# A pre-norm decoder layer: front batch by batch in plain fp32, scores of opposite row halves interleaved, written-out orders

**Trace summary.** The page is one execution under the profiler, slowest core; times in us unless marked ns, Lnnn a source line. Parts: engine busy times, 40 slices in busy tenths (PEclk is TensorE's granted clock), DMA queues, the critical chain, the costliest instruction groups (busy, mean ns, idle before and its releaser), DMA issues.

```text
span 153.1 us, 3449 instructions; the slowest of 8 cores (149.1 to 153.1 us)
## 1 busy us (share of the span) xinstructions
PE 136.5 (89%) x1360; PEld 95.5 (62%) x1365; DVE 100.6 (66%) x244; ACT 93.8 (61%) x181; POOL 75.3 (49%) x83
## 2 busy tenths in 40 slices
PE   6519926999999999999999999999999999778983
PEld 2217826886666688677677777786767657445551
DVE  2765028485548875657938937645884799989862
ACT  2225603334569877768895568455577486889960
POOL 1156905300655864547557474452543876725330
PEclk9995997899999999999999999999999999999999
DMA  4999665970000489000000800000000000000112
GB/s 132 253 265 228 94 186 87 294 316 11 4 0 2 141 137 137 4 0 4 2 0 4 268 6 4 0 4 0 0 2 4 0 0 4 0 0 0 41 34 69
DMA packets 8656, 10.49 MB, mean 68 GB/s; under 512 B 1312, under 2 KB 7456, under 8 KB 8512
## 3 DMA queue, kind: packets, MB, share of 16 engines
q1 hardware_dynamic: 7680, 9.41, 24.3%
q10 hardware_dynamic: 960, 0.85, 2.2%
HBM read 9.21 MB, written 1.05 MB: 67 GB/s over the span
## 4 chain that ended last, share of the span: by engine, by line
PE 72%; DMA 8%; DVE 6%; SPq 5%; ACT 5%; issue 3%; DVEq 0%; ACTq 0%
PE bank L377 8%; DMA nan_col<-in_mask_t 8%; PE bank L442 7%; PE bank L438 7%; PE bank L406 6%; PE bank L479 5%; PE bank L409 4%; PE bank L412 3%; PE bank L366 3%; PE bank L430 3%; PE bank L505 3%; PE bank L545 2%; PE bank L432 2%; PE bank L435 2%; PE bank L460 2%
## 5 line engine op out<-in xcount | busy, mean ns | idle before, releaser
L1243 POOL TENSOR_TENSOR p_lo<-p_full,p_hi 128x512 f16<-128x512 f32 x32 | 37.5, 1172 | 44.4 <-ACT p_full L718 44.4
L716 ACT ACTIVATE p_hi<-bank 128x512 f16<-128x512 f32 x32 | 19.1, 597 | 22.6 <-PE bank L442 22.3
L940 DVE TENSOR_REDUCE neg_max<-bank 128x4 f32<-128x512 f32 x32 | 21.6, 686 | 15.0 <-PE bank L409 9.0
L718 ACT ACTIVATE p_full<-bank 128x512 f32<-128x512 f32 x32 | 18.9, 592 | 0.0
L438 PEld LDWEIGHTS bank<-nm_t,head_bits 32*128 32x128 bf16 x128 | 7.1, 93 | 11.3 <-issue 11.3
L438 PE MATMUL bank<-nm_t,head_bits 32*128 32x128 bf16 x128 | 12.5, 217 | 0.0
L377 PE MATMUL bank<-q_parts,pick 128*128 128x128 f16 x128 | 8.9, 225 | 4.0 <-DVE q_parts L1212 4.0
L377 PEld LDWEIGHTS bank<-q_parts,pick 128*128 128x128 f16 x128 | 7.5, 100 | 4.8 <-issue 4.2
L894 ACT CAST stack_self<-bank 128x512 f16<-128x512 f32 x8 | 4.7, 590 | 8.5 <-PE bank L377 8.5
L479 PE MATMUL bank<-wo,yt 128*128 128x256 f32 x32 | 9.0, 404 | 1.0 <-ACT yt L722 1.0
L1288 POOL TENSOR_TENSOR c<-c,gate 128x512 f32<-128x512 f32 x5 | 6.5, 1319 | 5.5 <-DVE gate L1017 5.5
(11 more groups left out here) (188 smaller groups left out, 379.4 us busy)
## 6 DMA issues: line engine op xcount, KB each, us to landing
ffn_b<-in_up SPq DMA_DIRECT2D x1, 1024.0 KB, 11.5
w_raw<-in_gate SPq DMA_DIRECT2D x1, 1024.0 KB, 13.5
stack_cross<-parts_k SPq DMA_DIRECT2D x8, 128.0 KB, 4.8
w_raw<-in_down SPq DMA_DIRECT2D x1, 1024.0 KB, 5.2
x<-in_x SPq DMA_DIRECT2D x2, 256.0 KB, 3.9
pick<-in_pick SPq DMA_DIRECT2D x1, 512.0 KB, 7.7
ctx_t<-in_ctx_t SPq DMA_DIRECT2D x1, 512.0 KB, 10.4
wo<-in_wo SPq DMA_DIRECT2D x2, 256.0 KB, 8.9
```

Source lines behind the costliest of these rows:

```text
L716: nc.scalar.activation(p_hi[:, g * HG:(g + 1) * HG, :], rows, ACT.Exp)
L718: nc.scalar.activation(p_full[g % 2][:, :, :], rows, ACT.Exp).then_inc(exp_done, 1)
L940: nc.vector.tensor_reduce(neg_max[:, g * HG:(g + 1) * HG], s_bank[g % 2][:, :].rearrange("p (h t) -> p h t", t=T), AXX, ALU.max, negate=Tr ...
L1243: nc.gpsimd.tensor_tensor(p_lo[:, g * HG:(g + 1) * HG, :], p_full[g % 2][:, :, :], p_hi[:, g * HG:(g + 1) * HG, :], ALU.subtract).then_inc ...
```

**Starting point.**

- time, median of 3 runs: 154.79 us (153.49 to 157.18)
- span of the profiled execution, slowest core: 153.1 us (cores 149.1 to 153.1)
- TensorE busy: 136.5 us (89%), 1360 matmuls
- VectorE busy: 100.6 us (66%)
- ScalarE busy: 93.8 us (61%)
- GpSimd busy: 75.3 us (49%)
- DMA moved: 10.49 MB

**Reference program.**

```python
def softmax_attention(q, k, v, bias):            # per batch and head
    s = q @ k.T * 16 ** -0.5 + bias
    return softmax(s) @ v

h = layernorm(x)                                 # causal self-attention
x = x + self_attention(h @ Wq.T, h @ Wk.T, h @ Wv.T, causal) @ Wo.T
q = layernorm(x) @ Wq2.T + bq                    # cross-attention on ctx
k = ctx @ Wk2.T + bk
v = k @ Wv2.T + bv
x = x + cross_attention(q, k, v, fside + mask) @ Wo2.T + bo
g = bitlinear(layernorm(x), w_gate)              # 256 -> 1024, ternary weights,
u = bitlinear(layernorm(x), w_up)                # rows rounded to 8 bits
x = x + bitlinear(silu(g) * u, w_down)           # 1024 -> 256
```

**Change tried.** The kernel is built anew with the same stages; what it computes stays the same. Each batch has a front of its own in plain fp32 without split weights, and unit 0 runs before batches 1 to 3 have had theirs. Score matmuls use rows 0 to 63 and rows 64 to 127 of the array in turn and write two banks; the causal masks and the maxima are put in from 64 rows too. Selection matmuls have 64 rows and 256 columns. VectorE takes the maxima of two banks in one instruction. Both exponentials remain, in double buffers of eight heads. Most selected stacks are copied by ScalarE, which also does the last step of the ternary weights; VectorE clips them. Each feed-forward weight has a buffer of its own and is loaded at once, and inputs come already laid out. The filler matmuls are gone. Every engine's order is written out call by call.

```diff
-            def keep_clock(out, count):
-                for _ in range(count):
-                    nc.tensor.matmul(out[:, :], filler[:, 0:P], filler[:, :], start=True, stop=True, skip_group_check=True)
-            def width_major(w, data, first, done, tiles, rests_done=None):
-                products = [(wp, dp, k) for wp, dp in PASSES for k in range(KT)]
-                for mt in tiles:
-                    for s, (wp, dp, k) in enumerate(products):
-                        if rests_done is not None and dp and mt == tiles[0] and k == 0:
-                            pe.wait_ge(rests_done, PAIRS)
-                        last = nc.tensor.matmul(bank[first + mt][:, :], w_split[w][wp][:, k, mt * P:(mt + 1) * P],
-                                                data[dp][:, k, :], start=(s == 0), stop=(s == len(products) - 1))
-                    last.then_inc(done, 1)
+            def channels(weight, out, data, done):
+                for mt in range(KT):
+                    for k in range(KT):
+                        last = nc.tensor.matmul(out[:, mt * T:(mt + 1) * T], weight[:, k, mt * P:(mt + 1) * P], data(k),
+                                                start=(k == 0), stop=(k == KT - 1))
+                last.then_inc(done, 1)
 ...
-            def scores(u, g):
-                out = s_bank[g % 2]
 ...
-                for j in range(HG):
-                    hd = g * HG + j
-                    nc.tensor.matmul(out[:, j * T:(j + 1) * T], stack_of(u, 0, hd), stack_of(u, 1, hd), start=(j == 0),
-                                     stop=False, skip_group_check=True)
-                if is_cross(u):
-                    last = nc.tensor.matmul(out[:, :], ident_r[:, :], over_heads(pos_n[:, u % B, :]),
-                                            start=False, stop=True, skip_group_check=True)
-                else:
-                    last = nc.tensor.matmul(out[:, :], ident_bf, over_heads(causal[:, 0, :]),
-                                            start=False, stop=True, skip_group_check=True)
-                last.then_inc(s_ready, 1)
 ...
+            def masks(out, natural, swapped, first_bottom):
+                for half in ((1, 0) if first_bottom else (0, 1)):
+                    first = half == (1 if first_bottom else 0)
+                    cols = slice(0, T) if first else (slice(0, R) if first_bottom else slice(R, T))
+                    for i in range(2):
+                        rows = slice(i * R, (i + 1) * R)
+                        mask, one = (natural, IDENT) if i == half else (swapped, IDENT_SW)
+                        nc.tensor.matmul(per_head(out[i])[:, :, cols], bf[rows, one:one + P],
+                                         over_heads(bf[rows, mask + cols.start:mask + cols.stop]),
+                                         start=first, stop=False, skip_group_check=True)
+            def plain_scores(u, p):
+                stacks_ready(u)
+                if u == 0:
+                    pe.wait_ge(bits_in, 16)
+                if u == B:
+                    pe.wait_ge(posn_ready, 1)
+                    pe.wait_ge(ident_ready, 1)
+                free(pe, "plain", u, p)
+                first = area("plain", u, p)[0]
+                out = (bank[first], bank[first + 1])
+                if is_cross(u):
+                    for half in range(H2):
+                        nc.tensor.matmul(out[half], ident_r[:, :], over_heads(pos_n[:, u % B, :]), start=True, stop=False,
+                                         skip_group_check=True)
+                else:
+                    masks(out, CAUSAL, CAUSAL_SW, False)
+                for j in range(H4):
+                    for half in range(H2):
+                        last = nc.tensor.matmul(out[half][:, j * T:(j + 1) * T], stack_of(u, 0, half, p * H4 + j),
+                                                stack_of(u, 1, half, p * H4 + j), start=False, stop=(j == H4 - 1),
+                                                skip_group_check=True)
+                last.then_inc(s_ready, 1)
 ...
+            def turned_scores(u, p):
 ...
+                for j in range(H4):
+                    for half in range(H2):
+                        rows = slice(half * R, (half + 1) * R)
+                        nc.tensor.matmul(out[half][:, j * T:(j + 1) * T], head_cols[rows, p * H4 + j, :], nm_t[u % 2][rows, :],
+                                         start=False, stop=False, skip_group_check=True)
+                for j in range(H4):
+                    for half in range(H2):
+                        last = nc.tensor.matmul(out[half][:, j * T:(j + 1) * T], stack_of(u, 1, half, p * H4 + j),
+                                                stack_of(u, 0, half, p * H4 + j), start=False, stop=(j == H4 - 1),
+                                                skip_group_check=True)
+                last.then_inc(st_ready, 1)
 ...
+            def picks(n, b):
 ...
+                for jj in range(2):
+                    for s in range(2):
+                        for r in range(2):
+                            rows = slice(r * R, (r + 1) * R)
+                            last = nc.tensor.matmul(bank[first + r][:, jj * 256:(jj + 1) * 256], pick[rows, which, jj, s, :],
+                                                    parts_of(n, s, b)[rows], start=(s == 0), stop=(s == 1))
+                last.then_inc(pick_ps[n], 1)
 ...
-            def exps(u, g):
-                act.wait_ge(st_ready, u * NG + g + 1)
-                rows = st_bank[g % 2][:, :].rearrange("p (h t) -> p h t", t=T)
-                nc.scalar.activation(p_hi[:, g * HG:(g + 1) * HG, :], rows, ACT.Exp)
-                wait(act, pl_done, u * NG + g - 1)
-                nc.scalar.activation(p_full[g % 2][:, :, :], rows, ACT.Exp).then_inc(exp_done, 1)
+            def exps(u, p, half):
+                i = 2 * u + p
+                act.wait_ge(st_ready, i + 1)
+                wait(act, pv_done, i + 1 - NBUF)
+                nc.scalar.activation(p_hi[i % NBUF][:, half * H4:(half + 1) * H4, :], per_head(bank[2 + half]), ACT.Exp)
+                nc.scalar.activation(p_full[i % NBUF][:, half * H4:(half + 1) * H4, :], per_head(bank[2 + half]), ACT.Exp).then_inc(exp_done, 1)
 ...
+            def ternary_weight(j, half):
+                act.wait_ge(w_clip, HALVES * j + half + 1)
+                nc.scalar.activation(half_of(ternary[FFN[j]][:, :], half), half_of(ffn_raw[FFN[j]][:, :], half), ACT.Copy,
+                                     bias=-MAGIC).then_inc(w_tern, 1)
 ...
+            def row_max(u, p):
+                dve.wait_ge(s_ready, 2 * u + p + 1)
+                if p == 0:
+                    wait(dve, nm_ready, u - 1)
+                first = area("plain", u, p)[0] // 2
+                nc.vector.tensor_reduce(neg_max[u % 2][:, p * H8:(p + 1) * H8],
+                                        pair[first][:, :, :].rearrange("p n (h t) -> p (n h) t", t=T), AXX, ALU.max,
+                                        negate=True).then_inc(max_done, 1)
+            def clip_weight(j, half):
+                dve.wait_ge(w_round, HALVES * j + half + 1)
+                raw = half_of(ffn_raw[FFN[j]][:, :], half)
+                nc.vector.tensor_scalar(raw, raw, MAGIC + 1.0, MAGIC - 1.0, ALU.min, ALU.max).then_inc(w_clip, 1)
 ...
+            def rests(u, p, half):
+                i = 2 * u + p
+                pool.wait_ge(exp_done, 2 * i + half + 1)
+                own = slice(half * H4, (half + 1) * H4)
+                nc.gpsimd.tensor_tensor(p_lo[i % NBUF][:, own, :], p_full[i % NBUF][:, own, :], p_hi[i % NBUF][:, own, :], ALU.subtract).then_inc(pl_done, 1)
 ...
-            pe.wait_ge(filler_set, 1)
-            keep_clock(bank[5], 11)
-            pe.wait_ge(ident_in, 16)
-            turn_rows()
 ...
-            for t in range(UNITS - 1):
-                step(t)
-            last_steps()
+            turn_rows(0)
+            queries(0)
+            keys(0)
+            self_values(0)
+            picks("q1", 0)
+            picks("k1", 0)
+            cross_keys(0)
+            plain_scores(0, 0)
+            turn_rows(1)
+            plain_scores(0, 1)
+            keys(1)
+            turn_rows(2)
+            queries(1)
+            turn_rows(3)
+            turn_max(0)
+            keys(2)
+            picks("k1", 1)
+            turned_scores(0, 0)
+            self_values(1)
+            picks("q1", 1)
+            keys(3)
+            picks("k1", 2)
+            queries(2)
+            plain_scores(1, 0)
+            turned_scores(0, 1)
+            self_values(2)
+            plain_scores(1, 1)
+            queries(3)
 ...
+            turned_rows(0)
+            q_lead(0)
+            k_lead(0)
+            picked_row("k1", 0, 0)
+            v_lead(0)
+            picked_row("q1", 0, 0)
+            cross_keys(0)
+            turned_rows(1)
+            k_lead(1)
+            turned_rows(2)
+            turned_rows(3)
+            maxima(0)
+            q_lead(1)
```

(4 more changed lines are left out.)

**After the run.** Run time went down by 7.7%.

The kernel takes 142.12 us (median of 4 runs, 140.12 to 142.41) against 154.14 us (median of 4 runs, 151.83 to 157.18) before. The ratio is 0.9235, with a 95% interval of 0.9045 to 0.9426: 7.6% faster. The time lies in the range and above the forecast of 135 us.

What follows compares the result with a forecast made beforehand. TensorE was taken to bound the middle and latency the front. From 154.8 us: front -14, other batches' fronts +5, units -8, tail -3, giving about 135 us, range 125 to 147 us.

Steps and rivals of the forecast that it cites:

- The front was forecast 14 us shorter: Front, up to the first exponential: only one batch's share and no split weights on its path, so it comes 14 us earlier.
- the start at 23 us: End of the front: the first exponential was estimated to start at 23 us, against 37.26 us before.
- The other batches' fronts were to give back 5 us: Between the units' work: projections, copies and selections of batches 1 to 3 are still needed, giving back about 5 us.
- The overlap was to take a unit's groups from 3.9 to 2.2 us: TensorE in the units: twelve groups of four matmuls cost 3.9 us, about 2.2 us if opposite row halves overlap.
- ScalarE was to be the next limit, at 10 us a unit: Units: ScalarE, taking over copies and the ternary step, reaches about 10 us and limits; 10.2 us a unit counted, 8 us saved.
- The tail was to be 3 us shorter: Feed-forward after the units: left at 26 us, less 3 us for better orders.

**Why the prediction was right, and which of its steps were off.**

The change made the kernel faster, 142.12 us against 154.14 us (0.9235, 0.9045 to 0.9426). 135 us was forecast, with 125 to 147 us as the range. The gain was 12 us where 20 us was expected. In the median core the span fell by 13.7 us (149.7 to 136.0 us): 8.9 us in the front, up to the first exponential, 4.2 us in the units, from the first to the last lead exponential, and 0.8 us in the tail.

**The main cause** is two parts that each had to be there. The first is the overlap of score matmuls in opposite 64-row halves of TensorE: a group of eight takes 0.23 us, as long as a group of four takes when the halves are kept apart (0.23 us). With each bank formed as a whole behind its own mask, and thereby no overlap, the new kernel took 162.71 us, 20.6 us more than after (18.0 us in the median core) and more than the old one. The second is that unit 0 runs before the fronts of batches 1 to 3. With the order changed so that all fronts came first, it took 158.73 us, 16.6 us more than after; a part of that may be a granted clock of 0.58 and 0.77 in stretches of that run, and no run tells how much. The two are not added: each run undoes one part while the other stands.

What the overlap is worth on TensorE can be added up from the start of each matmul to the start of the next. In the cores at full clock the 384 matmuls of maxima and scores took 30.5 us before, 27.9 us in the new kernel with the halves kept apart, and 13.7 us after. So 14.2 us are the overlap, and 2.6 us came without it: the old maxima had 32 rows and four of them took 0.32 us, and with 64 rows, like the scores behind them, four take 0.23 us. The run with the halves apart also lost 8.2 us on the masks, so it shows the price of the whole arrangement of scores and masks in halves and not of the score matmuls alone. The order fills the room on TensorE with the other batches' fronts.

**The front was forecast 14 us shorter.** The first exponential came 11.8 us earlier in the slowest cores (37.3 to 25.5 us), and 8.9 us earlier in the median core (33.7 to 24.8 us). The term was too large, for two reasons, and this is the first step that was off. It was taken from a core that was late, and the start at 23 us left out VectorE's order. The chain of waits of the kernel after shows this stretch (start us, us, what):

```profile
2.12 8.93 DMA x<-in_x
11.07 0.44 DVE stats L1108
...
13.35 0.19 DVE mv L1109
13.56 0.15 DVE ve L1110
13.71 0.34 DVE q_parts L1118
14.10 1.89 PE pair L455 x16
```

VectorE waits for the rows of batches 1 to 3 and takes their statistics before the query rests of batch 0, whose lead ScalarE had formed by 9.9 us. That is read from the chain; no run moved the rests. The batchwise fp32 front is by itself not a fast one: with all fronts first it reached the first exponential at 44.7 us, 11 us later than the old front. Nor was the old front long because of the one late wait that was tried, for the biases and mask columns: in the old kernel with the key masks and this wait moved back the time stayed (0.999, 0.993 to 1.004). Other loads were not tried.

**The other batches' fronts were to give back 5 us.** Without them in it, the stretch from the first to the last lead exponential was 79.8 us; with them it is 85.3 us. That is 5.5 us, close to the forecast. The run without them had a lower clock in its first units (0.77 from 36 to 50 us and 0.87 from 50 to 64 us in the profiled core), so that the closeness is in part luck.

**The overlap was to take a unit's groups from 3.9 to 2.2 us.** From start to start they went from 3.8 to 1.7 us. Of the 2.1 us saved, 1.8 us are the overlap, about the 1.7 us that were forecast, and the rest is the change of the maxima from 32 to 64 rows, which the forecast did not count.

On this the Trainium skill, in "TensorE: Matmul & The Clock Gate", section "The mechanism", says that tiles of the array in different rows can run their matmuls at the same time. The trace agrees: eight in 0.23 us in both halves, against four in 0.23 us in one half. The section also says that matmuls start strictly in order. In the run with four of one half and then four of the other, eight still took 0.24 us and had begun two by two, where four of one half alone take 0.23 us. So here the measurement decides: the second half did not wait until the first was through. The trace does not name the half of each matmul.

**ScalarE was to be the next limit, at 10 us a unit.** This step was wrong. With 9.1 us of ScalarE's work left out (its passes over the feed-forward weights) the kernel took 142.23 us, the same. ScalarE had about 9 us of work a unit, not 10, and TensorE was still the busier of the two:

```profile
36.00:106.00 70.00, 62.75 (x874) 44.52 (x875) 55.68 (x118) 58.94 (x119) 41.74 (x40) 1.00 0.13 25
```

(length, TensorE, its weight loads, VectorE, ScalarE, GpSimd, clock, DMA share, GB/s; kernel after.) The units did take what was forecast, 10.0 us each without the other fronts (79.8 us for eight), but not for that reason: that was luck. TensorE stays near the limit up to about 88 us: it has 81% of the chain of waits from 36 to 88 us, and with the halves kept apart the stretch from the first to the last lead exponential was 13.3 us longer. From 88 to 106 us VectorE has over four fifths of the chain:

```profile
90.70 1.18 DVE h L1199
91.90 0.43 DVE act_inv L1235
...
92.94 1.22 DVE neg_max L1164
...
97.33 1.54 DVE raw_down L1229
98.87 1.06 DVE nm L1172
```

Its row maxima, the first steps of the feed-forward rows and the clipping of the weights stand in one line there. That VectorE is the bound of that stretch is read from the chain and from its 13.53 busy of 14 us; no run took work from it.

**The tail was to be 3 us shorter.** This was the largest miss in the slowest core: the tail took 28.9 us against 26.4 us before. Two things are in it. The better orders gave nothing: in the three cores whose clock stayed at 1.00 the tail took 26.3 to 26.4 us, as long as before. (Four others took 24.7 to 24.8 us, but the stretch ahead of it 84.7 to 86.8 us, where these three had 83.4 to 84.0 us.) And in the slowest core the clock fell. TensorE had been busy 3.9 and 3.3 of each 5 us from 96 to 106 us, and then the granted clock was 0.55, and 0.50 again from 118 us after a stretch with 0.72 us of work in three. With 18 matmuls of no use in its waits the clock stayed at 1.00 in all eight cores, no core fell back, and the time was 139.66 us. So about 2.5 us of the missing gain went because the change took the filler away and made TensorE idler. The two times are close to their noise (138.53 to 141.06 against 140.12 to 142.41 us); that the late core is gone is what the traces show.

**What to carry to other kernels.**

Matmuls with 64 rows in opposite halves of the array, in two banks, cost half: keep them next to each other with no matmul of 128 rows between, and keep groups of the same number of rows together. The room that this makes is worth something only if other work is ready to fill it, so move serial front work behind the start of the main loop. Once TensorE is no longer full, look at the granted clock of every core, the slowest first. And don't name an engine as the next limit from its busy share in one stretch without taking work from it.

**What was not expected of the hardware.**

The order of issue inside a group of eight did not matter: four matmuls of one half followed by four of the other took 0.24 us, as the alternating ones took 0.23 us.

A change in the number of rows costs time. Four matmuls of 32 rows ahead of some of 64 rows took 0.32 us, four of 64 rows ahead of others of 64 rows 0.23 us, and four of 64 rows ahead of one of 128 rows 0.31 us: 0.08 to 0.09 us more for each change.

VectorE's instructions got longer where GpSimd ran beside them. The normalisation of 128x256 ahead of the queries and the feed-forward took 568 to 594 ns on average before and 1084 ns after. One such pair in the timeline of the kernel after:

```profile
90.56 1.16 POOL L1441 TENSOR_TENSOR p_lo<-p_full,p_hi 128x512 f16<-128x512 f32 x1
90.70 1.17 DVE L1199 TENSOR_SCALAR h<-x,row_mv,row_rstd 128x256 f32<-128x256 f32 x1 [0.73 <-POOL row_rstd L1445]
```

With no GpSimd instruction begun ahead of it, the same instruction took 401 to 412 ns before and 406 ns after. In the other seven of its eight places in the kernel after, GpSimd had begun 68 to 140 ns before it or, once, 3 ns behind it, and each time VectorE ended 0.15 us after GpSimd did. Clipping a piece of a weight took 682 ns on average in one pair and 1456 to 1595 ns in the others; the two of 682 ns are those with no GpSimd instruction begun ahead of them. The Trainium skill, in "SBUF — State Buffer", section "Summary: rules for kernel authors", says that a VectorE instruction in one of its two-port modes and a GpSimd instruction do not run side by side: the second to issue is blocked until the first finishes. The rows agree: VectorE took 0.4 us where it had begun first or alone, and 0.8 to 1.3 us where GpSimd was at work. That the instruction ran in such a mode is not shown, and no run here parted the two engines.
